# A fused gated recurrence, int8 feed-forward and hyperbolic attention kernel: quantization levels held as int8, recurrent states written in place, reloads split in 18 pieces

## The diff under test

- **Recurrence.** ScalarE writes each state straight to its place in `k_hs`; the ring, its 16 DMA copies and the waits for them are gone.
- **Levels.** ScalarE writes scaled values as int8. The clip and the constant are gone, and one copy per tile pair turns int8 into bf16. In the hidden stage the copy is on GpSimd (the first two groups on VectorE); in ffn one pair each is on ScalarE, VectorE and GpSimd, and the matmuls take the pairs in the order in which they are made.
- **Maxima.** In the hidden stage, three reductions per group over pairs of tiles stand in place of two over three tiles.
- **ffn.** Each reload is three DMAs, and the 18 pieces go out over turns 0 to 8 instead of 6 whole ones over turns 0 to 5. The scaled rows go straight into `xout`, now three deep, and the residual is added there. The w_f1 chunks come every other group, and the bias product is eight accumulations on VectorE and one matmul in place of eight matmuls.
- **Attention.** The normalization and shift of the first group are on VectorE instead of GpSimd.

```diff
+        def state(t, c):
+            return k["hs"][:, t // H, c, t % H * P:(t % H + 1) * P]
+
+        def state_in(t, c):
+            return state(t - 1, c) if t else k["condt"][:, c, :]
+
+        def wait_state(eng, t, c):
+            if t:
+                eng.wait_ge(h_ready[c], t)
+            else:
+                eng.wait_ge(condt_ready, 1)
...
-                for c in range(C):
-                    sp.wait_ge(h_ready[c], (n + 1) * H + 1)
-                sp.dma_start(k["hs"][:, n:n + 1, :, :].rearrange("p g c r -> p (g c r)"),
-                             hring[:, :, half * H:(half + 1) * H, :].rearrange("p c t b -> p c (t b)")).then_inc(h_stored[half], 16)
...
-            for half in range(2):
-                sp.wait_ge(h_stored[half], 16 * (T // U))
...
-                    if t >= U and t % H == 0 and c == 0:
-                        act.wait_ge(h_stored[(t % U) // H], (t // U) * 16)
                     act.wait_ge(total_ready[c], t + 1)
-                    nc.scalar.activation(hring[:, c, t % U, :], total[:, c, :], ACT.Tanh).then_inc(h_ready[c], 1)
+                    nc.scalar.activation(state(t, c), total[:, c, :], ACT.Tanh).then_inc(h_ready[c], 1)
...
-                pool.wait_ge(rounded_ready, g + 1)
-                pool.tensor_scalar(rounded[:, g % 2, :, :], rounded[:, g % 2, :, :], ROUND + QMAX, ROUND - QMAX - 1.0,
-                                   ALU.min, ALU.max).then_inc(clipped, 1)
-                pool.wait_ge(clipped, g + 1 - EARLY)
+                pool.wait_ge(levels_ready, g + 1)
                 if g >= 3:
                     pool.wait_ge(prod_ready, (g - 2) * IC)
-                pool.tensor_scalar(xq[:, g % 3, :, :], rounded[:, g % 2, :, :], 1.0, -ROUND, ALU.mult, ALU.add).then_inc(xq_ready, 1)
+                pool.tensor_copy(xq[:, g % 3, :, :], levels[:, g % 2, :, :]).then_inc(xq_ready, 1)
...
-                nc.scalar.activation(rounded[:, g % 2, :, :], k["hs"][:, g, :, :], ACT.Copy,
-                                     bias=ROUND, scale=k["xinv"][:, 0:1]).then_inc(rounded_ready, 1)
-
-            def whole(g):
-                act.wait_ge(clipped_first, g + 1)
-                nc.scalar.activation(xq[:, g % 3, :, :], rounded[:, g % 2, :, :], ACT.Copy, bias=-ROUND).then_inc(xq_ready, 1)
+                nc.scalar.activation(levels[:, g % 2, :, :], k["hs"][:, g, :, :], ACT.Copy, scale=k["xinv"][:, 0:1]).then_inc(levels_ready, 1)
             act.wait_ge(scale_ready, 1)
             round_to(0)
             round_to(1)
-            whole(0)
-            whole(1)
...
             for g in range(EARLY):
-                dve.wait_ge(rounded_ready, g + 1)
-                nc.vector.tensor_scalar(rounded[:, g % 2, :, :], rounded[:, g % 2, :, :], ROUND + QMAX, ROUND - QMAX - 1.0,
-                                        ALU.min, ALU.max).then_inc(clipped_first, 1)
+                dve.wait_ge(levels_ready, g + 1)
+                nc.vector.tensor_copy(xq[:, g, :, :], levels[:, g, :, :]).then_inc(xq_ready, 1)
+                if g == 0:
+                    scale_weights()
...
-            def half_max(g, half):
-                hidden_done(dve, g * IC + half * HC + 1)
-                hidden_done(dve, g * IC + half * HC + HC - 1)
-                nc.vector.tensor_reduce(out=part[:, 2 * g + half:2 * g + half + 1], in_=place[g][:, half * HC:(half + 1) * HC, :],
+            def pair_max(g, q):
+                hidden_done(dve, g * IC + 2 * q)
+                hidden_done(dve, g * IC + 2 * q + 1)
+                nc.vector.tensor_reduce(out=part[:, 3 * g + q:3 * g + q + 1], in_=place[g][:, 2 * q:2 * q + 2, :],
                                         axis=AX.XY, op=ALU.max, apply_absolute_value=True).then_inc(group_max, 1)
...
-                    if j == 2 and g >= 1:
-                        half_max(g - 1, 1)
-                    if j == 3:
-                        half_max(g, 0)
+                    if j == 0 and g >= 1:
+                        pair_max(g - 1, 2)
+                    if j in (2, 3):
+                        pair_max(g, j - 2)
...
-        scaled = m.sb("scaled", [P, 2, 2, D])
-        xout = m.sb("xout", [P, 2, GT, D])
+        xout = m.sb("xout", [P, 3, GT, D])
...
+        RELOAD = (0, 0, 0, 1, 1, 1, 2, 3, 3, 4, 5, 5, 6, 6, 7, 7, 8, 8)
         NQ = IC // 2
+        LEVELS = (2, 1, 0)
+        JORDER = (4, 5, 2, 3, 0, 1)
+        def pair(n, q):
+            return place[order[n]][:, 2 * q:2 * q + 2, :]
+        def whole_pair(n, q):
+            return place[order[n]][:, 2 * q, 0:GR // 2].bitcast(I8).rearrange("p (j r) -> p j r", j=2)
...
-                if n < len(SPILLED):
-                    sp.wait_ge(whole_ready, 2 * (n + 1))
-                    sp.wait_ge(cut_ready, n + 1)
-                    sp.dma_start(place[SPILLED[n]], k["hid_dram"][n]).then_inc(hid_loaded[n], 16)
+                if n >= 1 and n + 1 < NG:
+                    load(n + 1)
+                for piece, turn in enumerate(RELOAD):
+                    if turn == n:
+                        r, q = piece // NQ, LEVELS[piece % NQ]
+                        if piece % NQ == 0:
+                            sp.wait_ge(act_whole, r + 1)
+                            sp.wait_ge(dve_whole, r + 1)
+                            sp.wait_ge(pool_whole, r + 1)
+                        sp.dma_start(place[SPILLED[r]][:, 2 * q:2 * q + 2, :], k["hid_dram"][r][:, 2 * q:2 * q + 2, :]).then_inc(hid_loaded[r], 16)
+                if n == 0:
+                    load_f(0)
+                    load_f(1)
+                if n % 2 == 0 and n // 2 + 2 < FC:
+                    load_f(n // 2 + 2)
...
-                nc.tensor.matmul(pb[0:1, :], b1c[:, f:f + 1], ff[:, f % 3, :], start=(f == 0), stop=(f == FC - 1)).then_inc(bias_ready, 1)
...
-                pe.wait_ge(floor_ready, n + 1)
-                pe.wait_ge(whole_ready, 2 * (n + 1))
...
-                        for j in range(IC):
+                        for j in JORDER:
+                            if half == 0 and r == 0 and j % 2 == 0:
+                                pe.wait_ge((act_whole, dve_whole, pool_whole)[j // 2], n + 1)
                             w = min(P, INNER - j * P)
                             last = nc.tensor.matmul(pd[at % 4][:, r * D:(r + 1) * D], hq[0:w, n % 2, j, rows], k["wdt"][0:w, j, :],
-                                                    start=(j == 0), stop=(j == IC - 1))
+                                                    start=(j == JORDER[0]), stop=(j == JORDER[-1]))
...
-                if 2 <= n < FC + 2:
-                    turn_f1(n - 2)
-                if 4 <= n < FC + 4:
-                    multiply_f1(n - 4)
-                if n == FC + 4:
-                    pe.wait_ge(bsq_ready, 1)
-                    pe.wait_ge(ones_ready, 1)
-                    nc.tensor.matmul(pmt[:, D:D + 1], ones[:, :], bsq[:, :], start=True, stop=True).then_inc(bb_ready, 1)
+                if n % 2 == 0:
+                    turn_f1(n // 2)
+                else:
+                    multiply_f1(n // 2)
...
+            pe.wait_ge(bias_ready, FC)
+            nc.tensor.matmul(pb[0:1, :], ones[:, 0:1], bsum[:, :], start=True, stop=True).then_inc(bias_summed, 1)
...
+                nc.scalar.activation(whole_pair(n, q), pair(n, q), ACT.Copy, scale=k["hinv"][:, 0:1]).then_inc(level_ready, 1)
...
+            def whole(n):
+                pool.wait_ge(level_ready, NQ * n + 1 + LEVELS.index(2))
+                if n >= 2:
+                    pool.wait_ge(down_ready, 2 * (n - 1))
+                pool.tensor_copy(hq[:, n % 2, 4:6, :], whole_pair(n, 2)).then_inc(pool_whole, 1)
...
-                    if n >= 2:
-                        pool.wait_ge(x_stored[n % 2], 16 * (n // 2))
-                pool.tensor_tensor(xout[:, n % 2, 2 * half:2 * half + 2, :], scaled[:, half, :, :],
+                rows = xout[:, n % 3, 2 * half:2 * half + 2, :]
+                pool.tensor_tensor(rows, rows,
...
-            def clip(n):
-                dve.wait_ge(level_ready, NQ * n + 2)
-                nc.vector.tensor_scalar(place[order[n]][:, 2:4, :], place[order[n]][:, 2:4, :], ROUND + QMAX, ROUND - QMAX - 1.0,
-                                        ALU.min, ALU.max).then_inc(dve_clipped, 1)
-            def cut(n):
-                dve.wait_ge(level_ready, NQ * n + 3)
+            def whole(n):
+                dve.wait_ge(level_ready, NQ * n + 1 + LEVELS.index(1))
                 if n >= 2:
                     dve.wait_ge(down_ready, 2 * (n - 1))
-                nc.vector.tensor_scalar(hq[:, n % 2, 4:6, :], place[order[n]][:, 4:6, :], ROUND + QMAX, ROUND,
-                                        ALU.min, ALU.subtract).then_inc(cut_ready, 1)
-            def floor(n):
-                dve.wait_ge(cut_ready, n + 1)
-                nc.vector.tensor_scalar(hq[:, n % 2, 4:6, :], hq[:, n % 2, 4:6, :], -QMAX - 1.0, None, ALU.max).then_inc(floor_ready, 1)
```

(105 more changed lines are left out.)

79 lines of the change are left out of this document (20 added, 59 removed).

## What the kernel has to compute

```python
# x: (128, 64, 256), every matrix f32
# layer 0: recurrence over 64 steps, state h starts from cond_1024 (128 x 256)
gate = sigmoid(h @ Wh.T + x_t @ Wz.T + b)
h = tanh(h * (1 - alpha) + gate * x_t)
# layer 0: feed-forward with fake quantization to whole levels in -128..127
xq = act_fake_quant(hs)      # scale = sigmoid(clip) * max|hs| / 127, one for the whole tensor
hid = silu(xq @ wq_gate.T) * (xq @ wq_up.T)          # inner size 704
x = x + act_fake_quant(hid) @ wq_down.T              # scale from max|hid|: needs all of hid first
# layer 1: hyperbolic attention and MLP with adaLN rows from cond (layer norm, q/k/v,
# 16 heads of 16, w_o, Moebius residual, w_f1 (256 x 1024), w_f2 (1024 x 256), Moebius residual),
# then a linear layer with weights quantized to blocks of fp6, and the residual
```

## Where the time went without the edit

| What | Value |
|---|---|
| Median of 3 runs | 1237.2 us (1237.11 to 1240.83) |
| Time of the profiled execution | 1240.05 us |
| Span of its trace | 1238.2 us |
| PE busy | 1068.4 us (86%) |
| DVE busy | 996.3 us (80%) |
| ACT busy | 868.2 us (70%) |
| POOL busy | 604.3 us (49%) |
| HBM read, written | 111.22 MB, 27.00 MB |

### Profiler output for the unedited kernel

The page is one execution under the profiler, slowest core; times in us unless marked ns, Lnnn a source line. Parts: engine busy times, 40 slices in busy tenths (PEclk is TensorE's granted clock), DMA queues, the critical chain, the costliest instruction groups (busy, mean ns, idle before and its releaser), DMA issues.

```text
span 1238.2 us, 21033 instructions
## 1 busy us (share of the span) xinstructions
PE 1068.4 (86%) x6272; PEld 753.2 (61%) x6294; DVE 996.3 (80%) x2422; ACT 868.2 (70%) x2278; POOL 604.3 (49%) x1059
## 2 busy tenths in 40 slices
PE   8999967774889179999999999999977688988885
PEld 7888843332444147777777777777766345555544
DVE  5888758886879557888888888888876799989984
ACT  3455558786978246777877777777756888888972
POOL 2345316653558432444444544444220366666764
PEclk9999979998899579999999999999977889989998
DMA  7334320341887533444444443443343546656633
GB/s 244 103 112 88 130 94 2 126 198 57 331 285 220 150 85 87 111 110 104 111 111 103 103 103 103 107 112 74 86 94 77 102 103 154 159 148 171 170 102 119
DMA packets 116291, 156.37 MB, mean 126 GB/s; under 512 B 9297, under 2 KB 99537, under 8 KB 114641
## 3 DMA queue, kind: packets, MB, share of 16 engines
q1 hardware_dynamic: 115632, 155.03, 45.4%
q10 hardware_dynamic: 544, 0.00, 0.0%
HBM read 111.22 MB, written 27.00 MB: 112 GB/s over the span
## 4 chain that ended last, share of the span: by engine, by line
PE 39%; DVE 10%; ACT 8%; issue 5%; POOL 3%; DMA 1%; SPq 0%; POOLq 0%; ACTq 0%; DVEq 0%
PE t_bk L2039 8%; PE t_fA L2053 7%; PE t_fB L2053 7%; PE t_bk L1396 4%; PE t_fB L2116 4%; PE t_bk L2026 3%; PE t_fB L1417 2%; PE t_bk L2095 2%; DVE t_o L2385 2%; DVE t_hsum L2369 1%; DVE t_y L2365 1%; ACT t_vbd L1461 1%; ACT t_vbd L1477 1%; ACT t_junk L1435 1%; ACT t_ysq L2169 1%
## 5 line engine op out<-in xcount | busy, mean ns | idle before, releaser
L1396 PE MATMUL t_bk<-k_w12g,t_ut 128*128 128x512 f32 x256 | 125.9, 615 | 2.3 <-ACT t_ut L1517 1.2
L412 POOL TENSOR_SCALAR s_hleak<-s_hring,k_leak 128x128 f32<-128x128 f32 x128 | 47.7, 372 | 102.2 <-ACT s_hring L367 94.8
L2053 PE MATMUL t_fA<-k_wqkv,t_ut 128*128 128x512 f32 (+1 forms) x256 | 92.8, 507 | 1.2 <-ACT t_ut L2152 1.2
L2053 PE MATMUL t_fB<-k_wqkv,t_ut 128*128 128x512 f32 (+1 forms) x256 | 91.3, 499 | 0.0
L1973 POOL TENSOR_TENSOR t_qk<-t_y,t_fac 128x512 f32<-128x512 f32 x64 | 67.5, 1087 | 40.1 <-DVE t_fac L2443 40.1
L280 PE MATMUL s_gsum<-s_hring,k_w0t 128*128 128x128 f32 x512 | 78.7, 297 | 7.7 <-ACT s_hring L367 3.0
L1396 PEld LDWEIGHTS t_bk<-k_w12g,t_ut 128*128 128x128 f32 x256 | 50.7, 199 | 53.7 <-issue 49.2
L757 ACT ACTIVATE a_silu<-a_pg,k_wxscale 128x512 f32<-128x512 f32 x96 | 64.5, 687 | 23.5 <-PE a_pu L715 21.7
L715 PE MATMUL a_pg<-a_xq,k_wgt 128*128 128x512 bf16 x185 | 57.1, 387 | 27.7 <-DVE k_own L809 14.0
L2385 DVE TENSOR_TENSOR t_o<-t_bk,t_rden 64x128 f32<-64x128 f32 x256 | 74.0, 289 | 8.3
L2026 PE MATMUL t_bk<-t_qbd,t_kpar 64*128 64x128 f32 x1024 | 77.1, 292 | 2.8 <-DMA t_qbd<-t_qt 1.7
(11 more groups left out here) (380 smaller groups left out, 3123.1 us busy)
## 6 DMA issues: line engine op xcount, KB each, us to landing
t_scb<-g_rows SPq DMA_DIRECT2D x64, 256.0 KB, 4.8
t_shb<-g_rows SPq DMA_DIRECT2D x64, 256.0 KB, 5.6
hidden_rows<-k_own SPq DMA_DIRECT2D x6, 1536.0 KB, 5.8
s_xrow<-in_x_dram SPq DMA_DIRECT2D x16, 512.0 KB, 3.7
k_hs<-s_hring SPq DMA_DIRECT2D x16, 512.0 KB, 3.1
b_xin<-in_x_dram SPq DMA_DIRECT2D x16, 512.0 KB, 4.9
x_rows<-b_xout SPq DMA_DIRECT2D x16, 512.0 KB, 5.3
t_xf<-x_rows SPq DMA_DIRECT2D x16, 512.0 KB, 4.0
```

The lines of the kernel that those rows point to most:

```text
L1396: last = nc.tensor.matmul(z.fW[:, j, :], z.ut[:, c, j * P:(j + 1) * P], k["w12g"][:, c, :], start=False, stop=(c == C - 1))
L2053: last = nc.tensor.matmul(dst[:, w0:w1], ut[:, c, j * P:(j + 1) * P], k["wqkv"][:, c, w0:w1], start=(c == 0), stop=(c == C - 1))
```

## Forecast, written ahead of the run

It saw no engine full in the hidden stage, and in ffn ACT and DVE full, then DMA at 384 GB/s. Savings of 2 + 1.5 + 10 + 11 + 5 = 29.5 us gave 1208 us, range 1197 to 1221 (8 in 10).

## Measured

The edit saved 2.3% of the run time.

The changed kernel takes 1211.4 us (median of 4 runs, 1208.91 to 1211.46), against 1238.8 us before (median of 4): a ratio of 0.977, with a 95% interval of 0.975 to 0.980. The profiled execution of the changed kernel took 1211.44 us, its span 1209.6 us.

The account below looks back on a forecast made before the run.

Parts of the forecast that it names:

- The seam after the recurrence: Between recurrence and hidden stage: 2 us without the last state's DMA, 1.5 us from fewer passes before the first matmul.
- The hidden stage: Three short reductions shorten delays of the DVE multiply freeing a PSUM pair: 7.5 to about 6.9 us a group, 10 in all.
- The start of ffn: At the start of ffn: 3 us gained, as part of 11 us forecast for ffn.
- The pace of ffn: Through ffn's groups: 8 us, ScalarE going from five passes to four and DVE losing a clip; later groups gain from this.
- the early groups: In ffn: the bytes stay, so these groups gain only from an earlier start and from reloads spread out.
- The start of attention: PE idles 18.06 us until GpSimd's shift; on DVE that work waits for no memsets: 5 us.
- What was gained passes through to the end: Savings ahead of the attention pipeline, whose own pace is left alone, should reach the kernel's end; no separate size.
- The rival named: Slow VectorE and GpSimd copies from int8 set ffn's pace and delay the hidden stage: about 1245 us; chance of slower 0.03.

## Review

### Why the prediction was right, and where it was not

The time forecast, 1208 us in a range of 1197 to 1221, holds the 1211.4 us measured, and the sign and the size are right. The kernel became faster mainly in two stages: 8.9 us in the hidden stage, where splitting the maxima lets VectorE free PSUM sooner, and 13.3 us in ffn (4.5 to its first product and 8.8 behind it). The terms of the forecast add up to 29.5 us and measure 28.7 us. Three differences that it did not name (1.9 and 1.2 us faster, 3.2 us slower) cancel, which is luck. Its terms, one by one:

**The seam after the recurrence: 2 us for a DMA no longer waited for, 1.5 us for a shorter way to the first product.** Right: from the last state to the next stage's first work it takes 1.7 us instead of 4.0, and from there to the first product 4.4 instead of 5.6. A further 1.9 us came before that, which the prediction did not name: the last state is reached at 167.9 instead of 169.8 us. In six other kernels with the same recurrence it is reached between 168.2 and 169.6, so much of this is not the change's own.

**The hidden stage: 10 us, because shorter reductions delay less the multiply that frees PSUM.** Right in mechanism, and 8.9 us in size. This is the largest cause of the measured gain that a run pins down: with the maxima alone put back to two reductions over three tiles, the stage took 122.0 us again instead of 113.6 (122.5 before), and TensorE's wait for the multiply into `k_own` was 16.8 us again instead of 9.8 (14.0 before). VectorE's work is nearly the same either way; three reductions of 1.22 us leave it 2.7 us idle in 60, two of 1.74 us left it 9.7. Whether the length of the reductions does it or their new places among the multiplies, that run does not part.

**The start of ffn: 3 us.** The first product came 4.5 us sooner after ScalarE's first pass, but the lead was gone within two groups. TensorE then waited 2.80 us for the first chunk of w_f1, the granted clock was 0.60 from 302 to 310 us, and the next group's 24 products took 6.14 us, where later groups take 3.6. With the f32 levels put back, and with them the wait for all three tile pairs, the first product came 5.0 us later and the first chunk's product only 0.4 us later.

**The pace of ffn: 8 us, the early groups held by the bytes and gaining only from an earlier start and the spread of the reloads, the later ones gaining from the passes taken away.** The size is right, 8.8 us, and half of the mechanism. The passes do what was said in the last eight groups: they took 38.1 us in the changed kernel and 42.8 us with the f32 levels put back (42.9 before, with one more w_f1 product among them). (The prediction counted one VectorE pass less a group; it is two, as three became one.) The step that failed is the early groups. The first eight took 47.5 us before and 41.8 after (41.3 to 42.1 in three traces of the unchanged stage), although the earlier start was lost, and with the f32 levels they took 40.9, so the levels are not the cause. Their bytes held them less than was forecast: from 323 to 353 us the DMA engines were full, but moved 402 GB/s, where 384 GB/s had been read as their bound. With the reloads alone put back to six whole transfers these eight groups took 43.7 us, so the spread, which the prediction did name, is worth some 2 us there. Parts that it left out count as well: they took 44.3 us with the bias product alone put back on TensorE, and 45.3 us with the buffer of new rows alone two groups deep. How the 5.7 us divide among the parts no run shows.

Of these parts the third turn of the buffer of new rows is the one that cannot be missing: with it two groups deep the stage took 101.1 us instead of 88.0 and the kernel 1226.5 us, as VectorE, which now scales straight into it, waited 23.4 us for stores to land. That is 4.3 us more than the 96.8 us of the kernel before, which had a separate buffer for the scaled rows. So the 13.1 us are what two turns cost once the rows are scaled straight in, and not a gain over the kernel before.

The end of the stage gives back a part. In the changed kernel VectorE works almost without a gap on scaling and statistics behind the last product, 8.1 us to the copy of the statistics, where it was 6.4 us before. So with the reloads put back, the bias product put back on TensorE, or the f32 levels, the last product came 6.0, 4.0 and 3.8 us later, and the stage ended only 3.0, 1.7 and 1.3 us later. The last two differences are no larger than that between three traces of the unchanged stage, 86.3 to 88.0 us. These worths do not add up to the 8.8 us and need not: each was measured with all the others in place.

**The start of attention: 5 us, as the work waits for no memsets on VectorE.** 2.9 us. The step left out that GpSimd's memsets run beside VectorE's four passes and hold them back: the first pass took 2.48 us and ended 0.14 us after a memset that had begun before it, the other three 0.40 us each, 3.44 us in all. With the memsets kept until the passes were done the four took 1.38 us, and the first transposes came 2.7 us sooner, 5.6 us sooner than before the change. But by the first product of the MLP's folded weights those 2.7 us were gone again, 530.0 us after the first load of rows against 530.1. The Trainium skill, page "SBUF — State Buffer", section "Who interferes with whom", says that VectorE and GpSimd share a pair of ports, and that where a `tensor_scalar` in a two-port mode meets a GpSimd instruction, the one that was issued first keeps the pair for its whole length and the other waits. By that rule VectorE waits for the memset to end and then runs at its own speed, and this trace agrees: 2.48 us, then 0.40 us a pass.

**What was gained passes through to the end.** Nearly. From the first product of the MLP's folded weights to the last store it takes 293.7 us in the changed kernel and 290.6 before, on unchanged code. The granted clock of TensorE in the fifth 50 us of that stretch is 0.93 against 1.00 (the first row is of the changed kernel, the second of the kernel before), and no other 50 us of it differ by more than 0.01:

```profile
core 0: us, PE busy (x) PEld busy (x) DVE busy (x) ACT busy (x) POOL busy (x), PEclk, DMA share, GB/s
1112.50:1162.50 50.00, 43.44 (x164) 26.68 (x166) 45.74 (x120) 43.92 (x160) 35.75 (x67) 0.93 0.57 142
1144.30:1194.30 50.00, 43.14 (x173) 25.78 (x175) 46.79 (x123) 45.88 (x167) 36.95 (x69) 1.00 0.59 147
```

Of six kernels that differ from the changed one in a single part ahead of that stretch, five have 290.5 to 291.1 us there; the sixth has 293.9, with the same clocks as the changed kernel. So the 3 us come and go between executions and are not a price of the change; they also keep totals that lie 2 or 3 us apart from deciding anything. The rival named, int8 sources that are slow to copy, did not come: a copy of 128x1024 from int8 to bf16 took 0.68 us at the quickest on VectorE and 1.03 us on GpSimd, where passes over as many f32 values had taken 0.68 and 1.04 us at the quickest before.

Left open: whether the length of the reductions or their place counts in the hidden stage; what int8 levels are worth there beside the short reductions; what the third buffer is worth in the kernel before; and whether a w_f1 load ahead of the reload pieces would keep the start. None was tried.

### What to carry to other kernels

- Where two engines hand a small ring of buffers to each other, split a long side job on one of them and spread its pieces: nearly the same VectorE work in three pieces instead of two took 8.4 us off a 122 us stage.
- Before results go straight into the buffer that a DMA stores from, give that buffer one more turn: with PSUM emptied into it, two turns took 13 us more than three in an 88 us stage.
- When an experiment undoes a part, look at both the last product and the end of the stage: here the last product moved 4 to 6 us and the end 1.3 to 3.0 us, as another engine's backlog stood between them.
- A head start for TensorE is worth only what the next wait leaves of it. Look at the clock behind the first gap, and order the loads so that the first small one does not queue behind large ones.

### What was not expected of the hardware

- A wait of 2.8 us on TensorE, soon after a stage's start, stood ahead of about 6 us at the lower level of its clock (1.2 of 2.4 GHz): 24 products of 128x256 in 6.14 us instead of 3.6. A head start of 4.5 us was gone after it. Where the wait was 1.41 us, they took 3.51 us.
- A GpSimd memset of 128x4096 f32, 3.52 us long, stopped a VectorE `tensor_scalar` of 128x256 f32 until it was over (2.48 us, 0.40 us for the next ones), although the two touch different tensors.
- ScalarE writes 128x1024 int8 from f32 in 1.14 us, the time that it took to write f32 in the kernel before.
